# Keys first in the preparation, filter banks 5, 6, 0, 7, loads in pieces, second pair's inverse on VectorE, new order

## What was changed

In the preparation, each part of it now ordered anew, the first pair's scores come in two steps, keys by keys first (from normalised keys alone) and queries by keys later (attn:0:0). The first pair's inverse is cut into three pieces with value projections between; the third and fourth pairs' short filters, the queries' normalisation and the temperature step move behind it into the list. The second pair's blocks are inverted on VectorE (inv:1:0 to inv:1:2). All 32 filter positions now lie in TensorE's list, in PSUM banks 5, 6, 0, 7 in place of 2, 3, 5, 6. The layer norm works in three parts instead of two. The gate and value expert weights are loaded and split in four pieces each, the down weights in four, and the scatter buffers are zeroed in four pieces each; these transfers are issued by ScalarE. The fixed lists of all engines are new throughout. The core of the diff:

```diff
--- before.py
+++ after.py
...
     "POOL": """
-        rn:1:0 off:1:0 inv:1:0 inv:1:1 inv:1:2 rn:2:0 mix_root:0:0 off:2:0 ln_root:0:0 inv:2:0 inv:2:1 inv:2:2 rn:3:0
-        scatter:0:0 off:3:0 mix_root:1:0 inv:3:0 inv:3:1 ln_root:1:0 inv:3:2 scatter:1:0 mix_root:2:0 gather:0:0 ln_root:2:0
-        scatter:2:0 gather:1:0 mix_root:3:0 ln_root:3:0 gather:2:0""",
+        rn:1:0 off:1:0 rn:2:0 mix_root:0:0 off:2:0 ln_root:0:0 inv:2:0 inv:2:1 inv:2:2 rn:3:0 scatter:0:0 mix_root:1:0
...
     "PE": """
-        conv:1:0 conv:1:1 t16:0:0 t16:0:1 t16:0:2 t16:0:3 fir:0:20 conv:1:2 t32:0:0 t32:0:1 t32:0:2 t32:0:3 conv:1:3 w:0:0
-        w:0:1 w:0:2 w:0:3 beta:1:0 u:0:0 fir:0:21 s:0:0 fir:0:22 u:0:1 fir:0:23 fir:0:24 s:0:1 fir:0:25 u:0:2 fir:0:26 s:0:2
-        fir:0:27 u:0:3 fir:0:28 s:0:3 fir:0:29 u:0:4 fir:0:30 s:0:4 g:1:0 u:0:5 fir:0:31 s:0:5 u:0:6 g:1:1 s:0:6 u:0:7
...
+        conv:1:0 conv:1:1 fir:0:0 fir:0:1 fir:0:2 fir:0:3 fir:0:4 attn:0:0 conv:1:2 t16:0:0 t16:0:1 t16:0:2 t16:0:3 conv:1:3
+        fir:0:5 fir:0:6 beta:1:0 fir:0:7 t32:0:0 fir:0:8 t32:0:1 fir:0:9 t32:0:2 fir:0:10 fir:0:11 t32:0:3 fir:0:12 fir:0:13
+        w:0:0 w:0:1 w:0:2 w:0:3 fir:0:14 fir:0:15 g:1:0 u:0:0 fir:0:16 s:0:0 g:1:1 u:0:1 fir:0:17 s:0:1 fir:0:18 u:0:2
+        conv:2:0 s:0:2 fir:0:19 fir:0:20 fir:0:21 u:0:3 fir:0:22 s:0:3 fir:0:23 conv:2:1 u:0:4 fir:0:24 s:0:4 fir:0:25
+        fir:0:26 u:0:5 fir:0:27 s:0:5 fir:0:28 u:0:6 fir:0:29 s:0:6 fir:0:30 fir:0:31 u:0:7 conv:2:2 s:0:7 conv:2:3 hx:0:0
+        beta:2:0 t16:1:0 t16:1:1 t16:1:2 t16:1:3 hx:0:1 t32:1:0 t32:1:1 t32:1:2 t32:1:3 hs:0:0 hs:0:1 w:1:0 w:1:1 w:1:2
...
     "ACT": """
-        square:0:0 k_silu:1:0 y_out:0:0 q_silu:1:0 w_out:0:0 tanh:1:0 u:0:0 s:0:0 reload:0:0 qk_sq:1:0 u:0:1 fir:0:23 s:0:1
...
+        temp:0:0 k_silu:1:0 y_out:0:0 q_silu:1:0 qk_sq:1:0 tanh:1:0 fir:0:7 square:0:0 w_out:0:0 fir:0:15 u:0:0 raw:0:0
+        s:0:0 u:0:1 raw:0:1 s:0:1 u:0:2 raw:0:2 s:0:2 u:0:3 raw:0:3 s:0:3 fir:0:23 k_silu:2:0 u:0:4 raw:0:4 s:0:4 square:0:3
+        u:0:5 raw:0:5 s:0:5 u:0:6 s:0:6 raw:0:6 fir:0:31 u:0:7 delta:0:0 square:0:1 raw:0:7 q_silu:2:0 square:0:2 qk_sq:2:0
+        tanh:2:0 y_out:1:0 gelu:0:0 gelu:0:1 w_out:1:0 u:1:0 zero:0:0 s:1:0 u:1:1 exp:0:0 zero:0:1 s:1:1 u:1:2 s:1:2 u:1:3
...
     "DVE": """
-        centre:0:0 vb:0:0 spread:0:0 t16t:0:0 k_hc:1:0 t32_add:0:0 split:0:0 q_hc:1:0 norms:1:0 centre:0:3 beta_hc:1:0
-        spread:0:3 norm:1:0 kb:1:0 split:0:1 mask:1:0 centre:0:1 mask:1:1 spread:0:1 vb:1:0 tr:1:0 centre:0:2 k_hc:2:0
...
+        norm_q:0:0 short:0:2 temp:0:0 k_hc:1:0 short:0:3 kb:0:0 t16t:0:0 mask_q:0:0 vb:0:0 q_hc:1:0 norms:1:0 beta_hc:1:0
+        centre:0:0 t32_add:0:0 spread:0:0 norm:1:0 kb:1:0 mask:1:0 mask:1:1 tr:1:0 split:0:0 split:0:1 inv:1:0 inv:1:1
+        centre:0:3 k_hc:2:0 spread:0:3 inv:1:2 split:0:2 split:0:3 split:0:4 split:0:5 vb:1:0 centre:0:1 centre:0:2 q_hc:2:0
+        t16t:1:0 spread:0:1 norms:2:0 spread:0:2 stats:0:0 beta_hc:2:0 t32_add:1:0 split:0:6 split:0:7 norm:2:0 kb:2:0
+        exp_in:0:0 mask:2:0 softmax:0:0 mix:0:0 mix:0:1 mix:0:2 centre:1:0 scale0:0:0 centre:1:3 centre:1:1 scale1:0:0
...
-        FIR = (2, 3, 5, 6)
+        FIR, TURN = (5, 6, 0, 7), (0, 2, 3, 1)
...
             sp.dma_start(toep_room[:, :], toep_in).then_inc(s["toep_loaded"], 16)
-            sp.wait_ge(s["ln_ms"], 2)
-            sp.dma_start(w2_sb[:], w2.rearrange("e (c p) d -> p (e c) d", p=P)).then_inc(s["expert_loaded"], 16)
-
-
             sp.wait_ge(s["zeros_ready"], 1)
-            for k in range(2):
-                sp.dma_start(xg_d[k].rearrange("(c p r) d -> p c (r d)", p=P, r=CHUNK),
-                             t16[:, :, :].rearrange("p m c -> p (m c)").unsqueeze(1).to_broadcast([P, CHUNKS, TOK])
-                             ).then_inc(s["rows_zeroed"], 16)
+            sp.dma_start(t_d.rearrange("m p j -> p m j"), t16[:, :, :]).then_inc(s["t_zeroed"], 16)
 
             def blocks_out(u):
...
-            norms(0)
+            pool.wait_ge(s["ms_ready"], 1)
+            power(1)
+            for z, v in ((before, 1.0), (after, 1.0), (w2e, 0.0)):
+                link(pool.memset(z[:], v))
+            link(pool.affine_select(out=before[:], in_=before[:], compare_op=ALU.is_gt, fill=0.0, base=0,
+                                    pattern=[[1, E], [-1, E]], channel_multiplier=0))
+            link(pool.affine_select(out=after[:], in_=after[:], compare_op=ALU.is_gt, fill=0.0, base=0,
+                                    pattern=[[-1, E], [1, E]], channel_multiplier=0))
+            pool.memset(stats[:], 0.0).then_inc(s["consts_ready"], 1)
+            ln_power(2)
             off_block(0)
+            pool.wait_ge(s["ms_ready"], 2)
+            power(0)
+            pool.memset(back[:], 0.0).then_inc(s["zero_rows"], 1)
             moe_consts()
...
+            def scores_first(k):
+
+                held()
+                pe.wait_ge(s[("kn_made", "kq_ready")[k]], 1)
+                bank = bank_of(0, *(("a_part", 2), ("masked", 2))[k])
+                ins = chunks(range(M), lambda m: bank, 32, lambda q, m: kq_t[q, 0, m, :], lambda q, m: kq_t[q, k, m, :])
+                ins.then_inc(s["g_done"], 1)
...
             turn(0)
             pe.wait_ge(s["xt_copied"], 1)
             project(0)
+            turn(1)
+            project_beta(0)
             project_v(0)
-            project_beta(0)
-            pe.wait_ge(s["b_tanh"], 1)
-            for i in range(1, NPAIR):
-                turn(i)
+            scores_first(0)
             project_v(1)
+            turn(2)
+            turn(3)
             project_v(2)
-            scores(0, 0)
-            scores(0, 1)
             project_v(3)
-            pe.wait_ge(s["v_ready"], NPAIR)
-            pe.wait_ge(s["toep_loaded"], 16)
-            for c in range(FIR_FIRST):
-                long_filter(c)
-            pe.wait_ge(s["long_ready"], 2)
+            for i in range(NPAIR):
+                held_by[4 + i] = ("v_silu", i + 1)
 
             def expert_product(bank, high, low, i):
 
...
-            def reload(p, _):
-                act.wait_ge(s["w_split"], 2)
-                act.dma_start(raw, w12.rearrange("e d f -> d e f")).then_inc(s["raw_loaded"], 16)
+            def raw_in(p, i):
+                k = i % PIECES
+                if i == 0:
+                    act.wait_ge(s["v_ready"], NPAIR)
+                    act.wait_ge(s["short_ready"], NPAIR)
+                if i >= PIECES:
+                    act.wait_ge(s["w_split"], 2 * k + 2)
+                of = (w11, w12)[i // PIECES].rearrange("e d f -> d e f")
+                act.dma_start(raw[:, 2 * k:2 * k + 2, :], of[:, 2 * k:2 * k + 2, :]).then_inc(raw_loaded[k], 16)
+
+            def zero_in(p, k):
+                act.wait_ge(s["zero_rows"], 1)
+                rows = xg_d[p][CHUNK * P * k:CHUNK * P * k + CHUNK * P, :]
+                act.dma_start(rows.rearrange("(p r) d -> p r d", r=CHUNK), back[:, 0, :, :]).then_inc(rows_zeroed[p], 16)
+
+            def down_in(p, k):
+                if k == 0:
+                    act.wait_ge(s["ln_ms"], 3)
+                act.dma_start(w2_sb[:, 4 * k:4 * k + 4, :],
+                              w2[2 * k:2 * k + 2].rearrange("e (c p) d -> p (e c) d", p=P)).then_inc(s["expert_loaded"], 16)
 
             def fir(p, c):
...
+            def first_norm(a, chain):
+                dve.wait_ge(s["qk_squared"], 2 - a)
+                chain(dve.tensor_reduce(ss[:, a, :], qk_sq[:, a, :, :], AX.X, ALU.add))
+                dve.tensor_scalar(ss[:, a, :], ss[:, a, :], 1e-6, None, ALU.add).then_inc(s["ms_ready"], 1)
...
+            def first_mask(k):
+
+                dve.wait_ge(s["g_done"], k + 1)
+                g = ps[0][:, :].rearrange("p (m j) -> p m j", m=M)
+                if k == 0:
+                    dve.wait_ge(s["beta_ready"], 1)
+                    dve.scalar_tensor_tensor(a_hc[:, :, :], g, -1.0, beta_two[0][:, :, :], ALU.mult,
+                                             ALU.mult).then_inc(s["a_part"], 2)
+                else:
+                    dve.tensor_tensor(attn_two[0][:, :, :], g, keep_up[:, :].unsqueeze(1).to_broadcast([P, M, C]),
+                                      ALU.mult).then_inc(s["masked"], 2)
+
...
+
+            first = norm
             k_hc(0)
+            normal(1)
+            first_norm(1, first)
+            centre(2)
             q_hc(0)
-            normal(1)
-            norms(0, first)
+            normal_k(0, first)
+            to_beta(0, first)
+            first_mask(0)
+            variance(2)
+            dve.wait_ge(s["pool_consts"], ALL_CONSTS)
+            dve.wait_ge(s["consts_ready"], 1)
+            turn_a(0)
+            first_norm(0, first)
+            normal(2)
             project_v(0)
             short_v(0)
-            to_beta(0, first)
-            normalise(0, first)
-            key_beta(0)
             project_v(1)
             short_v(1)
-            dve.wait_ge(s["pool_consts"], ALL_CONSTS)
```

(113 more changed lines are left out.)

199 lines of the change are left out of this document (97 added, 102 removed).

## What the kernel has to compute

```python
# L0_attn, x after a layer norm
q, k, v = (silu(short_conv(x @ W.T, taps)) for W, taps in ...)     # 4 taps, 4 heads of 32
beta = sigmoid(x @ Wb.T)
q, k = l2norm(q), l2norm(k); v = v * beta; kb = k * beta
# chunks of 32 tokens
A = where(tri, 0, -kb @ k.T)
for i in range(1, 32):                      # T = inverse of (1 - A)
    A[..., i, :i] += A[..., i, :] @ A[..., :, :i]
T = A + eye; u = T @ v; w = T @ kb
for each chunk:                             # 8 chunks, serial
    attn = where(tri_s, 0, q @ k.T)
    u_i = u - w @ S; o = q @ S + attn @ u_i; S = S + k.T @ u_i
short = fir_conv(v, 3 taps); longp = fir_conv(v, 63 taps)
gate_in = [x, mean and variance of short, longp, delta, v]
probs = floored softmax(gelu(gate_in @ w1.T + b1) @ w2.T ...)
x = x + rmsnorm(sum of probs * paths) @ Wo.T
# L0_ffn, x after a layer norm
topk of softmax(x @ Wg); out = sum over 2 experts of score * (silu(x @ W11) * (x @ W12)) @ W2
```

## The kernel as it stood

| | |
|---|---|
| time, median of 3 | 383.41 us (382.75 to 387.33) |
| profiled execution: its time, its span | 383.75 us, 381.6 us |
| granted TensorE clock, mean of the span | 0.879 |
| TensorE matmuls busy | 316.4 us (83%) |
| TensorE weight loads busy | 239.4 us (63%) |
| VectorE busy | 249.7 us (65%) |
| ScalarE busy | 151.2 us (40%) |
| GpSimd busy | 140.6 us (37%) |

### Profiler output for the unedited kernel

How to read it: one execution, slowest core, us unless ns; L and a number is a source line. 1 busy time by engine, 2 the same in 40 slices (tenths; PEclk the granted TensorE clock), 3 DMA queues, 4 the chain that set the end, 5 groups by cost and what they waited for, 6 DMA issues and landing times.

```text
span 381.6 us, 14408 instructions
## 1 busy us (share of the span) xinstructions
PE 316.4 (83%) x6259; PEld 239.4 (63%) x6259; DVE 249.7 (65%) x573; ACT 151.2 (40%) x269; POOL 140.6 (37%) x234
## 2 busy tenths in 40 slices
PE   8889894968897378887789979858989777899996
PEld 8344863557733265564477747647886556778886
DVE  2988871447354996676567986785757382853765
ACT  2452730230235212623425567333564744472221
POOL 3862400060037542877104650657205328015200
PEclk9999897865579669968958989976999989999999
DMA  7482333030030203021213021333111333111100
GB/s 231 184 275 81 51 43 113 3 113 4 5 43 0 43 4 46 2 44 45 73 32 65 12 42 29 100 91 98 47 31 55 112 83 77 56 29 48 29 27 27
DMA packets 57548, 23.81 MB, mean 62 GB/s; under 512 B 36624, under 2 KB 54800, under 8 KB 57360
## 3 DMA queue, kind: packets, MB, share of 16 engines
q1 hardware_dynamic: 54368, 18.45, 19.3%
q0 software_dynamic: 1536, 3.15, 3.0%
q10 hardware_dynamic: 1584, 1.31, 1.1%
HBM read 13.40 MB, written 9.50 MB: 60 GB/s over the span
## 4 chain that ended last, share of the span: by engine, by line
PE 57%; DVE 12%; issue 10%; DMA 7%; POOL 6%; ACT 5%; SPq 0%; DVEq 0%; POOLq 0%; ACTq 0%
PE psum L553 16%; PE psum L605 7%; PE psum L664 6%; PE psum L731 5%; PE psum L585 4%; PE psum L693 3%; PE psum L757 2%; PE psum L786 2%; PE psum L884 2%; POOL xg_d L494 2%; PE psum L794 2%; POOL back L504 2%; PE psum L718 1%; PE psum L780 1%; PE psum L742 1%
## 5 line engine op out<-in xcount | busy, mean ns | idle before, releaser
L494 POOL DMA_INDIRECT xg_d<-cen,slots x24 | 25.3, 1054 | 40.9 <-DVE slots L1372 32.6
L452 POOL TENSOR_TENSOR rn<-ss,mh 128x16 f32<-128x16 f32 x8 | 23.2, 2919 | 44.7 <-DVE ss L1206 44.7
L504 POOL DMA_INDIRECT back<-yg_d,slots x24 | 23.7, 987 | 35.6 <-DMA yg_d<-yg 27.3
L1408 DVE TENSOR_TENSOR v_room<-toep_room,psum 128x512 f32<-128x512 f32 (+1 forms) x24 | 15.6, 650 | 21.2 <-ACT toep_room L1007 19.6
L757 PE MATMUL psum<-w_sb,v_room 128*128 x180 | 26.1, 290 | 2.5 <-ACT v_room L1014 2.5
L553 PE MATMUL psum<-v_hc,toep_room 32*32 32x64 f32 x768 | 24.4, 284 | 3.1 <-issue 1.6
L757 PEld LDWEIGHTS psum<-w_sb,v_room 128*128 128x128 f32 x180 | 23.8, 200 | 4.7 <-issue 3.6
L457 POOL TENSOR_TENSOR a_off_t<-a_t,off_up 128x512 f32<-128x512 f32 x4 | 5.1, 1267 | 54.8 <-DVE a_t L1251 54.8
L553 PEld LDWEIGHTS psum<-v_hc,toep_room 32*32 32x32 f32 x768 | 21.4, 131 | 4.4 <-DVE v_hc L1181 2.3
L1007 ACT ACTIVATE toep_room<-psum 128x512 f32<-128x512 f32 (+1 forms) x24 | 13.7, 570 | 20.1 <-PE psum L731 19.9
L1104 ACT ACTIVATE s_sb<-psum 128x64 f32<-128x64 f32 x28 | 6.2, 222 | 34.9 <-PE psum L553 34.8
(11 more groups left out here) (264 smaller groups left out, 880.9 us busy)
## 6 DMA issues: line engine op xcount, KB each, us to landing
xg<-xg_d SPq DMA_DIRECT2D x12, 256.0 KB, 2.9
xg_d<-t SPq DMA_DIRECT2D x2, 1024.0 KB, 9.0
toep_room<-in_toep SPq DMA_DIRECT2D x1, 1536.0 KB, 12.2
yg_d<-wvc SPq DMA_DIRECT2D x6, 256.0 KB, 2.6
a_d<-a_hc SPq DMA_DIRECT2D x4, 256.0 KB, 3.0
t<-t_d SPq DMA_DIRECT2D x4, 256.0 KB, 3.1
v_room<-in_w SPq DMA_DIRECT2D x1, 1024.0 KB, 6.7
v_room<-in_w ACTq DMA_DIRECT2D x1, 1024.0 KB, 5.5
```

The source lines that it names most:

```text
L452: pool.tensor_tensor(rn[:, a, :], ss[:, a, :], mh[:, 0:M], ALU.pow).then_inc(s["rn_ready"], 1)
L494: pool.indirect_dma_start(xg_d[b % 2][:, :], to, cen2[:, j, :], None).then_inc(s["scattered"], 16)
L504: pool.indirect_dma_start(back[:, k, j, :], None, yg_d[c % 2][:, :], of).then_inc(s["gathered"], 16)
L1408: dve.tensor_tensor(gfu[:, i % 2, 0:n, :], sg[:, i % 2, :].rearrange("p (a f) -> p a f", a=2)[:, 0:n, :], psum[:, 5:5 + n, FF:2 * FF], ALU ...
```

## Expected

It took the delta rule's chain from engine to engine as the bound, TensorE filling gaps. Gains of 7 + 8 = 15 us, less 3 taken back: 383.4 - 15 + 3 = 371.4; predicted 371 us, from 360 to 384.

## Measured

The edit cost 1.7% of the run time.

The kernel after takes 389.28 us (median of 4, 386.68 to 392.46) against 383.32 us for the kernel before beside it: 1.017 times, interval 1.0111 to 1.0229; it is slower, and whether by over 2% the interval leaves open. Run once more later, as a reference for two experiments, it took 1.0121 times the kernel before (1.0046 to 1.0195). The profiled execution took 389.23 us, its span is 387.5 us. TensorE is busy 319.9 us (before 316.4), so it idles 67.6 us (before 65.2); the mean granted clock is 0.877 (before 0.879).

What follows compares the result with a forecast made beforehand.

Steps and rivals of the forecast that it cites:

- The inverse forward, "7 us earlier": First pair's inverse, before the first scan: taken forward, it ends near 44 us instead of 51.4, a gain of 7 us.
- The second pair, "8 us": Second pair's inverse runs inside the first scan, so most of TensorE's 9 us idle from 120 to 140 us goes: 8 us.
- I let them take back 3 us.: Allowance of 3 us lost again to moved filter positions and later pairs waiting on routing, scattered rows and their own scans.
- The rival: Moved filters (some 16 us) and ScalarE's issues stretch the first scan beyond its earlier start: near 392 us; slower by over 2%: 0.11.
- The rival's second half: First scan: 16 weight-piece and zero-row issues on ScalarE's queue between evacuations help stretch it; no size or chance of its own.
- let the tail keep its length: End of the kernel: the tail of dense expert products keeps its length, a change of none.

## Review

### Why the prediction was wrong

Forecast were 371 us and a faster kernel; measured were 389.28 us, 1.017 times the kernel before.

**Main cause.** Twenty of the 32 long-filter positions used to run while TensorE waited for the first pair's inverse, one between the returned inverse and the first scan, eleven in the scan. The change leaves five in the wait and puts eleven between the inverse and the scan and sixteen into the scan. TensorE was busy 18.05 of 20 us from 40 to 60 us before and 14.60 after. From the first t16 product, the first that needs the returned inverse T, to the scan's start, the filter products take 9.46 us of TensorE instead of 1.33. First all instructions of that stretch, then those on the filter's input alone, before and after (length, then TensorE's busy us):

```profile
57.90:75.20 17.30, 12.39 (x452) 7.39 (x456) 6.01 (x6) 2.27 (x4) 0.00 (x0) 0.80 0.19 61
53.24:79.10 25.86, 19.23 (x746) 14.88 (x750) 13.00 (x23) 6.18 (x9) 5.76 (x2) 0.80 0.02 4
```

```profile
57.90:75.20 17.30, 1.33 (x42) 1.17 (x46) 0.00 (x0) 0.00 (x0) 0.80 0.19 61
53.24:79.10 25.86, 9.46 (x276) 7.37 (x280) 0.67 (x1) 0.00 (x0) 0.80 0.02 4
```

So the first scan, whose inverse came back earlier, started at 79.1 us instead of 75.2 and ended at 117.1 us instead of 110.5: 6.6 us later, where the whole kernel became 5.9 us longer in span. The 2.7 us that it gained in length are not the filters' alone: it carries 13.2 us of filter products instead of 9.7, and 9.6 us of the third pair's projections instead of 3.9; the two were not separated. With eight positions put back into the wait, and nothing else touched, the first scan started at 75.8 us and the kernel took 383.80 us, 0.997 times the time of before (0.9927 to 1.0014), against 1.017 and 1.0121 for the change as it stands. The same edit was worth 4 us by the medians (1.0099 to 1.0046) with the lists from the third pair's experts on in the order of before, and took 1.0301 to 1.0119 on top of a refilled second scan; in the traces of these three runs the first scan starts 3.3 to 5.1 us earlier for it. Its size is known only as 0.5 to 2%.

**The inverse forward, "7 us earlier".** The mechanism was right, the size a little off: the inverse ended 5.5 us earlier (45.9 against 51.4 us). The step that failed is the next one, that the scan would come earlier by as much. The sum counted the inverse as the path, but between its return and the first scan TensorE had work of its own: from the first t16 product to the first u step it took 25.9 us (53.2 to 79.1), before 17.3 us (57.9 to 75.2). T in SBUF 4.7 us earlier met a stretch that was 8.6 us longer: TensorE was busy 6.8 us more in it and idle 1.7 us more. The prediction saw the moved filters, put all of them between the scan's steps, and priced them only in its rival, at some 16 us; the twenty took 13.4 us of TensorE in the trace of before. Even with eight of them back in the wait the scan started at 73.4 to 75.8 us in these three traces, against 75.2 before: the earlier inverse brought the scan forward by 1.8 us at the most.

**The second pair, "8 us".** The condition came true: the second pair's inverse ended 17 us earlier, TensorE's idle time from 120 to 140 us fell from 9.0 to 4.1 us, and the second scan ended 14.6 us earlier (157.3 against 171.9). The failed step is taking that idle time off the end. The work that had filled the second scan now followed it; most of the scan ran bare, at a mean clock of 0.62 instead of 0.87 (0.72 when the kernel after was run again); and the third scan started 13.4 us later than before (198.3 against 184.9 us). TensorE's idle time over the whole span went from 65.2 to 67.6 us: it was moved, not removed. From the first scan's end to the third scan's start the kernel after takes 81.2 us, before 74.4; from the third scan's start on it needs 189.2 us instead of 196.7, with 2.1 us less of TensorE's busy time left to do (167.0 against 169.1). The two nearly cancel (+6.8 and -7.5), which leaves the 6.6 us of the first scan.

**"I let them take back 3 us."** The allowance was too small and had no row behind it. What takes the gain back in this stretch could not be undone: with both the third pair's transpose and the first pair's routing ahead of the second scan's end the kernel took 388.4 us, with the transpose alone 393.8 and with the routing alone 389.1, at ratios of 1.0096 to 1.0111 no gain clear of the noise against 1.0121 and 1.017; with the second scan refilled and the third pair's products ahead of the routing it took 394.3 us, 1.0301. In each, another entry of a list held the gain: with both, the routing words, ready at 184.4 us; with the transpose alone, the routing's layer norm behind two pieces of the inverse (first scatter at 190.3 us instead of 184.7); with the routing alone, the last pair's projections, 8 us ahead of the first pair's turned rows; with the scan refilled, the position products, 6.8 us late behind an eviction. That these lists wait entry by entry is what the Trainium skill says of the queues (PSUM — Partial Sum Buffer, Engine vs sequencer instructions: strict FIFO on ScalarE, VectorE and GpSimd, matmuls in program order), and the traces agree: with both taken forward T's load was issued at 176.7 us, and its first product ran at 185.6 us, behind the entry that waited for the words. Which order would keep the 14.6 us stays open.

**The rival.** That the moved filters stretch the first scan by more than it starts earlier was named, with 392 us, and 389 is near it. The way was in part another: the scan did not start earlier but 3.9 us later, and was then 2.7 us longer. The rival's second half, DMA issues on ScalarE between the evacuations, did not show: in the first scan of the kernel after, no wait for ScalarE stands in TensorE's 7.6 us of idle time (before, 1.0 of 6.6 us), and a weight piece's issue took about 0.4 us while TensorE worked. No run took these issues away.

**The last 3 us.** The prediction let the tail keep its length. From the fourth scan's end to the end of the span the kernel after takes 99.9 us, before 96.8. The tail's lists put back in the order of before left it at 99.6 us, so it is not their order. The stretches, before and after (length, then TensorE's busy us; the clock is the third number from the end):

```profile
284.80:381.60 96.80, 84.04 (x498) 70.25 (x498) 58.84 (x150) 41.19 (x67) 27.16 (x26) 0.98 0.19 54
```

```profile
287.60:387.50 99.90, 87.46 (x498) 72.47 (x498) 59.78 (x155) 41.42 (x68) 27.10 (x26) 0.93 0.18 52
```

TensorE's idle time is no longer (12.4 us, before 12.8): the same 498 matmuls take 3.4 us more at a lower mean clock. Why the clock was lower there was not found.

### What to carry to other kernels

When a latency on one engine is cut, look at what the waiting engine did in the meantime: work that moves out of the wait can land on the path at its full price, as 8.1 us of filter products did here in a stretch that became 8.6 us longer. Idle time that a change removes from one stretch counts only if the total of the bound engine falls (here it went from 65.2 to 67.6 us); follow the moved work to the place where its list puts it. And when every engine runs a fixed list, taking one entry forward helps only if nothing ahead of its consumers still waits for another chain.

### What the runs showed of the hardware

In the second scan of the kernel after, TensorE lost its clock where the steps had nothing between them. The same instruction, the first product of a scan step (two records), from the chain of waits of the kernel after, in the first scan and in the second:

```profile
103.92 0.36 PE psum L895 x2
```

```profile
142.06 0.66 PE psum L895 x2
145.09 0.66 PE psum L895 x2
```

The granted clock is 0.50 from 140 to 160 us, that is 1.2 GHz throughout, with TensorE busy 13.5 of 20 us; in the first scan it is 0.82 in the mean, with filters between the steps and TensorE busy 30.4 of 38 us. The Trainium skill (TensorE: Matmul & The Clock Gate, Part 1) names these two levels, 1.2 and 2.4 GHz, and says that they are set by how busy the engine was. Both levels are in the trace: the clock is 1.00 at the row of 0.36 us and 0.50 at those of 0.66 us. But work between the steps did not always keep the clock: the first scan of the kernel before had filters between its steps too and TensorE busy 28.7 of 35.3 us, at a mean clock of 0.56. What decides between the two is not shown. A step of the bare scan takes 3.03 us (142.06 to 145.09), of which ScalarE's two evictions are 0.45 us.

TensorE also stood still at moments for which the profile shows no releaser: 2.58 us at 54.2 us in the kernel after, 4.63 us at 59.2 us before, 21.8 us in all ahead of the small matmuls after and 19.8 us before. What it waits for there was not tried. The trace has a hint: the profile lists 51 packets of 16 KB on a DMA queue of the kind "instruction", and each of the four longest of these stands in the kernel after (2.96, 2.58, 2.43 and 1.86 us) has one of them within 0.6 us of its start; the next longest, 1.68 us, has none. That TensorE waited for them is not shown.
